# Shared expert's products, each split into three float32r products, with the splitting done on ScalarE and VectorE

### What does this kernel compute?

```python
    out = (sel * topk_scores.astype(flat.dtype)[:, :, None]).sum(axis=1)
    out = out + jax.nn.silu(flat @ sgate_w.T) * (flat @ sup_w.T) @ sdown_w.T
    return out.reshape(B, T, D)
...
    x = x + _L1_ffn_ref(_layernorm(x, axis=-1), ...)
```

### What was edited?

Each float32 operand of the shared expert is written as high + low, where high is the operand rounded to the float32r type (ScalarE, a copy) and low is the rest (VectorE, a subtraction). Each product becomes three float32r products: high by high, low weight by high data, high weight by low data (the other way round for down). Gate and up are so from unit 4 on (block 1); the first block's gate and up stay float32. All down products are so. ScalarE and VectorE split the four halves of the gate and up weights in steps 0 to 3, the two halves of the down weights in steps 0 and 1, a quarter of the next block's input in each step, and each unit's 128x512 hidden rows one step after they are made. The hidden rows proper have 2 buffers and their halves 8 each; the residual has 2 tiles instead of 32.

```diff
--- before.py
+++ after.py
@@ -1753,11 +1753,19 @@
         self.g, self.units = g, 4 * blocks
         self.MC = MS // P
         self.sg = [sb(f"sg{i}", [P, MS]) for i in range(2)]
-        self.h = [sb(f"h{i}", [P, 512]) for i in range(8)]
+        self.h = [sb(f"h{i}", [P, 512]) for i in range(2)]
+        self.h_high, self.h_low = ([sb(f"h_{n}{i}", [P, 512], F32R) for i in range(8)] for n in ("high", "low"))
+        self.d_high, self.d_low = (sb(f"sd_{n}", [P, MS // P * D], F32R) for n in ("high", "low"))
+        self.hh_done, self.hl_done, self.dh_done, self.dl_done = (
+            sem(n) for n in ("hh_done", "hl_done", "dh_done", "dl_done"))
         self.x3 = [sb(f"x3{i}", [P, D]) for i in range(2)]
         self.g_mm, self.u_mm, self.sg_done, self.h_done, self.y_mm, self.xs_done = (
             sem(n) for n in ("g_mm", "u_mm", "sg_done", "h_done", "y_mm", "xs_done"))
         self.s_x3 = [sem(f"s_x3{i}") for i in range(2)]
+        self.x_high, self.x_low = ([sb(f"x_{n}{i}", [P, DC * 512], F32R) for i in range(2)] for n in ("high", "low"))
+        self.w_high, self.w_low = ([sb(f"{w}_{n}", [P, DC * MS], F32R) for w in ("sg", "su")] for n in ("high", "low"))
+        self.xh_done, self.xl_done, self.wh_done, self.wl_done = (
+            sem(n) for n in ("xh_done", "xl_done", "wh_done", "wl_done"))
         self.ps_g, self.ps_u, self.ps_y = banks
 
     def behind(self, c):
@@ -1767,25 +1775,38 @@
     def tensor(self, pe, c):
         g = self.g
         if c.within(self.units):
-            block = c.div(4)
-            for ps, w, s_mm, s_free in ((self.ps_g, g.sg_w, self.g_mm, self.sg_done),
-                                        (self.ps_u, g.su_w, self.u_mm, self.h_done)):
+            block, m, split = c.div(4), c.mod(4), c.n >= 4
+            if split and m == 0:
+                pe.wait_ge(self.xl_done, c.n)
+                pe.wait_ge(self.wl_done, 4)
+            for i, (ps, w, s_mm, s_free) in enumerate(((self.ps_g, g.sg_w, self.g_mm, self.sg_done),
+                                                       (self.ps_u, g.su_w, self.u_mm, self.h_done))):
 
                 wait(pe, s_free, c.n)
                 for d in range(DC):
-                    m = c.mod(4)
-                    last = pe.matmul(ps[:, :], w[:, d * MS + m * P:d * MS + (m + 1) * P],
-                                     g.xn4T[:, bass.ds(block.n * 512 + d * NTOK, 512)],
-                                     start=(d == 0), stop=(d == DC - 1))
+                    at = slice(d * MS + m * P, d * MS + (m + 1) * P)
+                    if split:
+                        w_high, w_low = self.w_high[i][:, at], self.w_low[i][:, at]
+                        x_high, x_low = (x[block.mod(2)][:, d * 512:(d + 1) * 512] for x in (self.x_high, self.x_low))
+                        pe.matmul(ps[:, :], w_high, x_high, start=(d == 0), stop=False)
+                        pe.matmul(ps[:, :], w_low, x_high, start=False, stop=False)
+                        last = pe.matmul(ps[:, :], w_high, x_low, start=False, stop=(d == DC - 1))
+                    else:
+                        last = pe.matmul(ps[:, :], w[:, at], g.xn4T[:, bass.ds(block.n * 512 + d * NTOK, 512)],
+                                         start=(d == 0), stop=(d == DC - 1))
                 last.then_inc(s_mm, 1)
         if (t := self.behind(c)) is not None:
 
-            pe.wait_ge(self.h_done, t.div(4).n * 4 + 4)
+            pe.wait_ge(self.hl_done, t.div(4).n * 4 + 4)
+            if t.n == 0:
+                pe.wait_ge(self.dl_done, 2)
             wait(pe, self.xs_done, t.n)
             for m in range(self.MC):
-                q = t.mod(4)
-                last = pe.matmul(self.ps_y[:, 0:D], self.h[4 * t.div(4).mod(2) + m][:, q * P:(q + 1) * P],
-                                 g.sd_w[:, m * D:(m + 1) * D], start=(m == 0), stop=(m == self.MC - 1))
+                q, at = t.mod(4), slice(m * D, (m + 1) * D)
+                h_high, h_low = (h[4 * t.div(4).mod(2) + m][:, q * P:(q + 1) * P] for h in (self.h_high, self.h_low))
+                pe.matmul(self.ps_y[:, 0:D], h_high, self.d_high[:, at], start=(m == 0), stop=False)
+                pe.matmul(self.ps_y[:, 0:D], h_high, self.d_low[:, at], start=False, stop=False)
+                last = pe.matmul(self.ps_y[:, 0:D], h_low, self.d_high[:, at], start=False, stop=(m == self.MC - 1))
             last.then_inc(self.y_mm, 1)
 
     def silu(self, act, c):
@@ -1796,20 +1817,82 @@
             wait(act, self.h_done, c.shift(-1).n)
             act.activation(self.sg[p][:, :], self.ps_g[:, :], ACT.Silu).then_inc(self.sg_done, 1)
 
+    def quarter(self, c):
+
+        d, part = c.mod(4) // 2, c.mod(4) % 2
+        block, at = c.div(4).shift(1), d * 512 + part * 256
+        whole = self.g.xn4T[:, bass.ds(block.n * 512 + d * NTOK + part * 256, 256)]
+        return whole, self.x_high[block.mod(2)][:, at:at + 256], self.x_low[block.mod(2)][:, at:at + 256]
+
+    def weight_half(self, c):
+
+        i, d = c.mod(4) // 2, c.mod(4) % 2
+        at = slice(d * MS, (d + 1) * MS)
+        return (self.g.sg_w, self.g.su_w)[i][:, at], self.w_high[i][:, at], self.w_low[i][:, at]
+
+    def round_next(self, act, c):
+
+        if c.within(4):
+            whole, high, low = self.weight_half(c)
+            act.activation(high, whole, ACT.Copy).then_inc(self.wh_done, 1)
+        if c.within(self.units - 4):
+            whole, high, low = self.quarter(c)
+
+            wait(act, self.u_mm, c.div(4).n * 4)
+            act.activation(high, whole, ACT.Copy).then_inc(self.xh_done, 1)
+
+    def rest_next(self, dve, c):
+
+        if c.within(4):
+            whole, high, low = self.weight_half(c)
+            dve.wait_ge(self.wh_done, c.n + 1)
+            dve.tensor_tensor(low, whole, high, ALU.subtract).then_inc(self.wl_done, 1)
+        if c.within(self.units - 4):
+            whole, high, low = self.quarter(c)
+            dve.wait_ge(self.xh_done, c.n + 1)
+            dve.tensor_tensor(low, whole, high, ALU.subtract).then_inc(self.xl_done, 1)
+
+    def down_half(self, c):
+
+        at = slice(c.mod(2) * 512, (c.mod(2) + 1) * 512)
+        return self.g.sd_w[:, at], self.d_high[:, at], self.d_low[:, at]
+
+    def round_h(self, act, c):
+
+        if c.within(2):
+            whole, high, low = self.down_half(c)
+            act.activation(high, whole, ACT.Copy).then_inc(self.dh_done, 1)
+        if (t := c.shift(-1)).within(self.units):
+            act.wait_ge(self.h_done, t.n + 1)
+
+            wait(act, self.y_mm, (t.div(4).n - 1) * 4)
+            act.activation(self.h_high[t.mod(8)][:, :], self.h[t.mod(2)][:, :], ACT.Copy).then_inc(self.hh_done, 1)
+
+    def rest_h(self, dve, c):
+
+        if c.within(2):
+            whole, high, low = self.down_half(c)
+            dve.wait_ge(self.dh_done, c.n + 1)
+            dve.tensor_tensor(low, whole, high, ALU.subtract).then_inc(self.dl_done, 1)
+        if (t := c.shift(-1)).within(self.units):
+            dve.wait_ge(self.hh_done, t.n + 1)
+            dve.tensor_tensor(self.h_low[t.mod(8)][:, :], self.h[t.mod(2)][:, :], self.h_high[t.mod(8)][:, :],
+                              ALU.subtract).then_inc(self.hl_done, 1)
+
     def vector(self, dve, c, kept):
 
+        self.rest_h(dve, c)
         if c.within(self.units):
-
-            wait(dve, self.y_mm, (c.div(4).n - 1) * 4)
             dve.wait_ge(self.sg_done, c.n + 1)
             dve.wait_ge(self.u_mm, c.n + 1)
-            dve.tensor_tensor(self.h[c.mod(8)][:, :], self.ps_u[:, :], self.sg[c.mod(2)][:, :], ALU.mult)\
+            dve.tensor_tensor(self.h[c.mod(2)][:, :], self.ps_u[:, :], self.sg[c.mod(2)][:, :], ALU.mult)\
                 .then_inc(self.h_done, 1)
+        self.rest_next(dve, c)
         if (t := self.behind(c)) is not None:
             p = t.mod(2)
             dve.wait_ge(self.y_mm, t.n + 1)
             dve.wait_ge(self.s_x3[p], (t.div(2).n + 1) * 16)
-            dve.tensor_tensor(kept[:, bass.ds(t.n * D, D)], self.ps_y[:, 0:D], self.x3[p][:, :], ALU.add)\
+            dve.tensor_tensor(kept[t.mod(2)][:, :], self.ps_y[:, 0:D], self.x3[p][:, :], ALU.add)\
                 .then_inc(self.xs_done, 1)
 
     def load(self, eng, c):
@@ -2049,7 +2132,7 @@
 
 
         yg = [[sb(f"yg{i}{k}", [P, D]) for k in range(K1)] for i in range(GB)]
-        kept = sb("kept", [P, NT * D])
+        kept = [sb(f"kept{i}", [P, D]) for i in range(2)]
         acc = [[sb(f"acc{i}{k}", [P, D]) for k in range(K1)] for i in range(2)]
         passed = sem("passed_pool")
         s_g = [sem(f"s_g{i}") for i in range(GB)]
@@ -2089,7 +2172,7 @@
                 sh.vector(dve, t.shift(AHEAD), kept)
                 p = t.mod(2)
                 dve.wait_ge(sh.xs_done, t.n + 1)
-                residual = kept[:, bass.ds(t.n * D, D)]
+                residual = kept[p][:, :]
                 dve.wait_ge(s_g[t.mod(GB)], (t.div(GB).n + 1) * 16 * K1)
 
                 wait(dve, st[p], t.div(2).n * 16)
@@ -2107,7 +2190,9 @@
```

(2 more changed lines are left out.)

### What does the profiler show before the change?

The page is one execution under the profiler, slowest core; times in us unless marked ns, Lnnn a source line. Parts: engine busy times, 40 slices in busy tenths (PEclk is TensorE's granted clock), DMA queues, the critical chain, the costliest instruction groups (busy, mean ns, idle before and its releaser), DMA issues. The chain is left out here.

```text
span 1478.0 us, 28657 instructions
## 1 busy us (share of the span) xinstructions
PE 1344.1 (91%) x7631; PEld 1034.7 (70%) x7632; DVE 766.0 (52%) x2021; ACT 579.0 (39%) x1282; POOL 648.1 (44%) x873
## 2 busy tenths in 40 slices
PE   6996999999769999999999499937999999989996
PEld 3664777777448888888888377714888888745554
DVE  4783788888652223233222488785233333325556
ACT  1453677777323222222222166625433333211110
POOL 1211556665203333333332255403655555257776
PEclk9997999999799999999999699956999999999999
DMA  2118132222622111111111565353655556735554
GB/s 93 51 35 318 62 101 78 96 82 96 261 88 103 50 53 51 52 50 50 49 51 43 183 189 180 118 239 103 197 164 161 160 163 151 141 96 154 151 154 143
DMA packets 108191, 175.78 MB, mean 119 GB/s; under 512 B 16587, under 2 KB 82908, under 8 KB 104670
## 3 DMA queue, kind: packets, MB, share of 16 engines
q1 hardware_dynamic: 72270, 96.11, 19.0%
q0 software_dynamic: 20736, 56.65, 14.1%
q10 hardware_dynamic: 15120, 22.24, 4.2%
HBM read 115.13 MB, written 59.77 MB: 118 GB/s over the span
## 5 line engine op out<-in xcount | busy, mean ns | idle before, releaser
L1908 POOL DMA_INDIRECT m_xg<-t_xn,token x160 | 151.4, 946 | 155.5 <-PE psum L2000 68.7
L2070 POOL DMA_INDIRECT su_yg<-t_y,slot x128 | 125.1, 977 | 77.5 <-issue 33.6
L2012 PE MATMUL psum<-gu,m_xT 128*128 x640 | 152.6, 382 | 0.0
L1429 PE MATMUL psum<-w,m_hT 128*128 x576 | 136.3, 380 | 0.8 <-ACT m_hT L1348 0.8
L1367 DVE TENSOR_TENSOR m_h<-psum,m_h 128x512 f32<-128x512 f32 x72 | 49.8, 691 | 164.0 <-ACT m_h L1342 164.0
L2012 PEld LDWEIGHTS psum<-gu,m_xT 128*128 128x128 f32 x640 | 116.4, 192 | 12.8
L1408 PE MATMUL psum<-w,m_xT_high 128*128 x288 | 120.7, 419 | 0.0
L1971 DVE TENSOR_TENSOR m_h<-psum,m_sg 128x256 f32<-128x256 f32 x80 | 34.0, 425 | 160.9 <-ACT m_sg L1950 160.9
L1408 PE MATMUL psum<-w_low,m_xT_high 128*128 x288 | 114.3, 397 | 0.0
L1408 PE MATMUL psum<-w,m_xT_low 128*128 x288 | 114.2, 397 | 0.0
L1429 PEld LDWEIGHTS psum<-w,m_hT 128*128 128x128 f32 x576 | 103.8, 190 | 12.4 <-issue 1.2
(11 more groups left out here) (287 smaller groups left out, 3077.3 us busy)
## 6 DMA issues: line engine op xcount, KB each, us to landing
t_y<-m_y SPq DMA_DIRECT2D x80, 256.0 KB, 2.1
w<-in_w SPq DMA_DIRECT2D x8, 1024.0 KB, 15.4
t_x<-at_x SPq DMA_DIRECT2D x64, 128.0 KB, 1.8
t_w_low<-at_low ACTq DMA_DIRECT2D x64, 128.0 KB, 1.7
w_low<-t_w_low SPq DMA_DIRECT2D x8, 1024.0 KB, 13.2
at_yg<-t_y SPq DMA_DIRECT2D x32, 256.0 KB, 2.8
gu<-in_gu ACTq DMA_DIRECT2D x8, 1024.0 KB, 12.5
w<-in_x SPq DMA_DIRECT2D x16, 256.0 KB, 2.7
```

Source lines behind the costliest of these rows:

```text
L1429: last = pe.matmul(ps_y[:, 0:D], hT[:, c * P:(c + 1) * P], g.w2[:, bass.ds(ex * (MC * D) + c * D, D)], start=(c == 0), stop=(c == MC - 1))
L1908: pool.indirect_dma_start(out=xg[p][:, k * D:(k + 1) * D], out_offset=None, in_=g.xn4, in_offset=bass.IndirectOffsetOnAxis(ap=g.token[:, a ...
L2012: last = pe.matmul(ps_gu[p][:, k * 2 * M1:(k + 1) * 2 * M1], xT[p][:, at:at + P], g.gu[:, bass.ds(ex[k] * (DC * 2 * M1) + c * 2 * M1, 2 * ...
L2070: pool.indirect_dma_start(out=yg[p][k][:, :], out_offset=None, in_=g.y1, in_offset=bass.IndirectOffsetOnAxis(ap=g.slot[:, at:at + 1], axis ...
```

### How fast was the old version?

| | |
|---|---|
| median of 3 runs | 1479.55 us |
| profiled execution, its own time | 1479.82 us |
| span of that profile | 1478.0 us |
| last stage, first matmul to the end | 1297.6 to 1478.0 us |
| TensorE busy, 1320 to 1440 us | 120.0 of 120 us, granted clock 1.00 |
| TensorE busy, 1440 to 1478 us | 26.0 of 38 us, granted clock 0.92 |
| VectorE busy, 1320 to 1440 us | 69.9 of 120 us |
| ScalarE busy, 1320 to 1440 us | 13.7 of 120 us |
| gathers of the last stage (L2070, 128 of them) | mean 977 ns each |
| VectorE, silu(gate) times up (L1806, 128x512 from PSUM) | mean 691 ns |
| VectorE, down plus residual (L1812, 128x256 from PSUM) | mean 422 ns |
| VectorE, weighted add of a gathered row (L2099, 128x256 from SBUF, four per tile) | mean 486 ns |
| ScalarE, silu (L1797, 128x512) | mean 597 ns |

### What was predicted before the run?

GpSimd's gathers alone were to set the last stage's pace, 5.1 us per tile; 2.6 us of waits vanish, less about 0.5 us for a later first tile, net about 2 us, giving 1478.0 us, range 1473.5 to 1484.

### Did it help?

New time over old: 1.0025, so close to no change.

The change made the kernel slightly slower: 1482.6 us against 1479.1 us, 1.0025 times the time before, 95% interval 1.0017 to 1.0033. The forecast was 1478.0 us and a small gain.

The account below looks back on a forecast made before the run.

Parts of the forecast that it names:

- TensorE's new price: Last stage, TensorE per unit: gate and up fall to 2.8 us, down to 1.6 us, together 4.4 us instead of 5.16.
- The way that was named to the other side: Last stage: weight loads hold down products at 0.2 us each, unit 5.3 us, end near 1486 us; chance of slower 0.22.
- GpSimd as the new pace: Last stage: GpSimd's four gathers per tile, 5.1 us, alone set the pace, above TensorE's 4.4 us per unit.
- GpSimd's waits: GpSimd between last-stage gathers: some 9.8 us idle; 2.6 us vanish, the first wait of about 7.2 us stays.
- a later first tile: Start of last stage: block 1 begins 2.2 us late, units 4 and 5 save 2 x 0.63, tile about 0.5 later.
- the gather's own price: Last stage, each GpSimd gather: 977 ns from the table, plus 0.30 us between two, 5.1 us per four.
- what more VectorE work may add to the gathers: Last-stage gathers: a deduction of unstated size from the net gain; they go from 946 to 977 ns once VectorE is busy.
- 4.3 us of VectorE work per step: Last stage, VectorE: about 0.6 + 0.4 us more per step, 4.3 us in all, not reaching GpSimd's 5.1.

### Why was the prediction wrong?

The main cause: once TensorE is quicker, the last stage is paced by GpSimd's gathers alone, and the new 128x512 subtraction for the hidden rows' low half, with both operands in SBUF, holds one gather in four. The 128 gathers went from 125.1 to 130.8 us busy. With the same subtraction taking one operand from an idle PSUM bank, at the same place and length, they went back to 124.8 us and the kernel from 1.0025 to 0.998 of the time before (1476.1 us, interval 0.9971 to 0.9989). That variant computes a wrong low half; it shows the cause and is no repair.

**TensorE's new price: right.** The forecast took 2.8 us for gate and up and 1.6 us for down, 4.4 us per unit against 5.16. Measured were 12 x 0.23 = 2.8 us and 1.43 us, 4.2 us. The way that was named to the other side, down products held by their weight loads at 0.2 us each, did not happen: they follow each other every 0.12 us.

**GpSimd as the new pace: right.** The forecast said that only GpSimd's waits could be won, about 2.6 us, less 0.5 us for a later first tile. Its idle time between gathers fell by 2.2 us, from 47.9 to 45.7. The parts fit less well than the sum. The first tile's buffer came back 0.6 us later, counted from the first gather (27.8 against 27.1 us), close to the forecast 0.5, though 2.2 us of delay less 2 x 0.63 saved makes 0.9. But the wait for it did not grow: it went from 7.5 to 7.3 us, because the 16 gathers before it had themselves become 0.8 us longer. With two of three split products left out from step 12 on, TensorE idle for half of the stretch and its granted clock at 0.61, the kernel took 1.0019 times the time before, as much as the full change within the intervals.

**The step that failed: the gather's own price.** The sum kept 977 ns for a gather and said only that the net gain of 2 us would be "less what more VectorE work may add to the gathers", with no size. That term measured 5.7 us: the mean gather went to 1022 ns. It is the net of two: the new subtraction lengthened gathers by 8.1 us, and weighted adds lengthened them by 1.4 us where it had been 3.9. With -2.2 us of waits and +5.7 us of gathers the stage is 3.5 us longer, and the kernel is slower by those 3.5 us. (The forecast's 4.3 us of VectorE work per step, where its rows give 3.1 + 1.0 = 4.1, came to 3.9; nothing hung on it.)

**What the trace before showed already.** The forecast took 946 and 977 ns for the gather's price with VectorE idle and with VectorE busy. They are the median and the mean of the same 128 gathers: 100 take about 946 ns, most of them with VectorE at work, and 28 take 1.02 to 1.19 us. All 28 begin 0.11 to 0.29 us behind the start of a weighted add, which has its operands in SBUF. Two timelines of the kernel before, one of GpSimd and one of VectorE:

```profile
1358.12 0.95 POOL L2070 DMA_INDIRECT su_yg<-t_y,slot  x1 [0.30 <-issue]
1359.38 1.18 POOL L2070 DMA_INDIRECT su_yg<-t_y,slot  x1 [0.30 <-issue]
1360.86 0.95 POOL L2070 DMA_INDIRECT su_yg<-t_y,slot  x1 [0.30 <-issue]
1362.12 0.95 POOL L2070 DMA_INDIRECT su_yg<-t_y,slot  x1 [0.32 <-issue]
...
1358.20 0.69 DVE L1806 TENSOR_TENSOR sh_h<-psum,sh_sg 128x512 f32<-128x512 f32 x1 [2.65 <-PE psum L1787]
1358.81 0.41 DVE L1812 TENSOR_TENSOR su_kept<-psum,sh_x 128x256 f32<-128x256 f32 x1
1359.25 0.48 DVE L2099 SCALAR_TENSOR_TENSOR su_acc<-su_yg,weight,su_kept 128x256 f32<-128x256 f32 x1
1359.78 1.54 DVE L2099 SCALAR_TENSOR_TENSOR su_acc<-su_yg,weight,su_acc 128x256 f32<-128x256 f32 x3
1361.73 0.69 DVE L1806 TENSOR_TENSOR sh_h<-psum,sh_sg 128x512 f32<-128x512 f32 x1 [0.41 <-PE psum L1777]
```

The gather at 1359.38 starts 0.13 us behind an add of 0.48 us and takes 1.18 us; the one at 1362.12, which begins 0.39 us behind the start of a VectorE instruction of 0.69 us that reads PSUM, takes 0.95. A weighted add is over in 0.48 us and lengthened a gather by 0.24 us at most in this trace; the subtraction takes 0.69 us and lengthened one by up to 0.39 us. It also stands directly behind the adds, and the adds start when a gather lands, so the meeting repeats for every tile: in the changed kernel the fourth gather of every tile from 1365 to 1452 us takes 1.20 to 1.34 us.

The Trainium skill, page "SBUF — State Buffer", section "Who interferes with whom", says that VectorE and GpSimd share one pair of SBUF ports as an exclusive lock, that a VectorE instruction with two SBUF inputs contends with a GpSimd instruction that reads SBUF, and that one with at most one SBUF input doesn't, outside the modes that use both ports. The traces here agree: 1.32 us for a gather behind the subtraction from SBUF, 0.95 us behind the one with a PSUM operand. The same section also says that a `tensor_tensor`, which this subtraction is, did not stall DMA in a probe, and infers as the reason that descriptor generation needs the pair's write side and the `tensor_tensor` only its read side; these gathers, which take their row numbers from SBUF, were held, and there the measurement decides.

**VectorE's work as such: not it.** With the change VectorE is busy 58 of 80 us. With the same work in another order, the subtraction behind the next unit's product, the kernel took 1.0005 times the time before, and 12 gathers instead of 25 took 1.20 us or more. That order was expected to win all of it back and won a good part of it (1480.4 against 1482.6 us); it moves the meetings, and new ones appear.

**When the hold is free.** The kernel before with one such subtraction more per step, both operands in SBUF, took 1.0003 times its time (0.9994 to 1.0012), though its gathers grew from 125.1 to 127.2 us: TensorE, busy in 80.00 of 80 us, still set the pace at 5.16 us per tile. In these runs time is lost only when both come together: TensorE no longer the pace, and a subtraction that holds the gathers.

**What each half is worth.** With gate and up split and the down products left in float32 the kernel took 0.9988 of the time before (0.9978 to 0.9998). So the first half brings about 1.8 us (0.3 to 3.3 by the interval), and the split of the down products costs about 5.5 us on top (1.0025 less 0.9988, of 1479 us; 4.5 us by the medians). The forecast of 1478.0 us is what that half alone measured, 1478.1 us; it was made for the whole change, so this agreement is chance.

### What carries over to other kernels?

When two engines are nearly level, taking work from the one leaves the other's price per item as the whole answer, so ask first what the added work does to that price. If the pace is set by indirect DMAs of GpSimd, look at each VectorE instruction with two SBUF operands that runs when a gather starts. A mean of 977 ns above a median of 946 is a warning that some gathers are held, and a timeline of both engines shows by which instruction. What helped here was one operand in PSUM; putting the same subtraction at another place helped in part only.

### What did the hardware show beyond that?

- Overlap alone says little; which of the two starts first decides. In the eight traces 247 gathers of this stage began 0.11 us or more behind the start of a VectorE instruction with two SBUF operands that ran on for at least 0.15 us. Each took 0.95 us plus what was left of that instruction less 0.13 us, within 0.03 us. In the changed kernel, for instance, 0.17 us behind the start of the 0.68 us subtraction it was 1.34 us, and 0.30 us behind it 1.20 us. Between 0 and 0.10 us behind the start both happened (0.06 us behind: 0.96 us once, 1.44 us once).
- A gather that is under way when such an instruction starts isn't lengthened by it. With the subtraction moved behind the next unit's product, 21 gathers had been under way for 0.27 to 0.87 us when it started; one, which had begun behind another instruction from SBUF, took 1.27 us, the others 0.94 or 0.95 us. Behind an instruction with a PSUM operand none of 146 gathers in the eight traces took more than 0.95 us.
- At a granted clock of 1.00 (1370 to 1375 us) float32r products of 256 columns follow each other every 0.12 us, half of the 0.23 us of those of 512 columns; the loads of 128x128 weights between them don't show.
- TensorE at a granted clock of 0.61 through 1380 to 1440 us cost this kernel nothing, since it was not what the stage waited for.
